# 16-head attentions: key chunks weighed two at a time instead of one at a time

## What was changed

After the scores of a chunk, nothing is weighed until three chunks are lagging; then two of them are weighed in steps that follow one another in the loop, where the kernel before weighed one. The time given to the second is that of the first plus the first one's share of the job. The "out" step (ScalarE's copy of a finished job's sums) follows directly on the last weighing of its job, one chunk of scores earlier than before.

```diff
             lagging.append(("weigh", n, c))
             if len(lagging) > LAG:
-                timed.append((n + done / total, lagging.pop(0)))
-                done += HG * job.width(c)
-                if n and c == LAG - 1:
-                    timed.append((n + done / total, ("out", n - 1, 0)))
+                for weigh in lagging[:PAIR]:
+                    timed.append((n + done / total, weigh))
+                    done += HG * job.width(c)
+                    if n and weigh[1:] == (n - 1, jobs[n - 1].chunks[-1]):
+                        timed.append((n + done / total, ("out", n - 1, 0)))
+                lagging = lagging[PAIR:]
     timed += [(last + 1.1, weigh) for weigh in lagging] + [(last + 1.5, ("out", last, 0))]
...
-LAG = 2
+LAG, PAIR = 2, 2
```

## The computation

```python
def _L0_attn_ref(x, Wq, Wk, Wv, Wo, bo):          # x (2, 1024, 128), H = 16
    q, k, v = split_heads(x @ Wq), split_heads(x @ Wk), split_heads(x @ Wv)
    scores = jnp.einsum('bhqd,bhkd->bhqk', q, k)
    scores = jnp.where(jnp.tril(jnp.ones((n, n), dtype=bool)), scores, -jnp.inf)
    attn = jax.nn.softmax(scores / np.sqrt(HD).astype(np.float32), axis=-1)
    ctx = jnp.einsum('bhqk,bhkd->bhqd', attn, v)
    return ctx.transpose(0, 2, 1, 3).reshape(b, n, D) @ Wo + bo

def _L0_ffn_ref(...):                              # first part
    scores = jnp.einsum('bhsk,bhtk->bhst', Q[..., :KPH], K) / math.sqrt(KPH)
    attn = jax.nn.softmax(scores, axis=-1)
    ao = jnp.einsum('bhst,bhtv->bhsv', attn, V)
    ...

x = _layernorm(x + _L0_attn_ref(...))
x = _layernorm(x + _L0_ffn_ref(...))
x = _layernorm(x + _L1_attn_ref(...))
x = _layernorm(x + _L1_ffn_ref(...))
```

## Baseline

| | |
|---|---|
| time before, median of 3 runs | 472.56 us (472.21 to 473.26) |
| profiled execution | 470.89 us, span 469.2 us on its slowest core |
| TensorE matmul busy over the span | 410.8 us (88%) |
| VectorE / ScalarE / GpSimd busy | 282.2 (60%) / 244.3 (52%) / 92.2 us (20%) |
| weighing, first to last matmul, both attentions | 44.3 to 283.1 us |
| weighing, TensorE busy | 61.3 us |
| exponentials, ScalarE busy | 112.6 us in 216 instructions, 50.0 us idle before them |
| score matmuls, TensorE busy | 79.8 us |
| matmuls of the max steps, TensorE busy | 87.6 us |

### Profiler output for the unedited kernel

How to read it: one execution, slowest core, us unless ns; L and a number is a source line. 1 busy time by engine, 2 the same in 40 slices (tenths; PEclk the granted TensorE clock), 3 DMA queues, 4 the chain that set the end, 5 groups by cost and what they waited for, 6 DMA issues and landing times. The chain is left out here.

```text
span 469.2 us, 7516 instructions; the slowest of 8 cores (464.7 to 469.2 us)
## 1 busy us (share of the span) xinstructions
PE 410.8 (88%) x2555; PEld 252.5 (54%) x2555; DVE 282.2 (60%) x736; ACT 244.3 (52%) x473; POOL 92.2 (20%) x136
## 2 busy tenths in 40 slices
PE   4879999999999998677899996978899889997992
PEld 2446556555545554344666563855564455544892
DVE  2379986869536611538777701645678978572533
ACT  1336475757677662533566773547384342324453
POOL 5181001121212421200000001304001475310000
PEclk9999999999999999998899999889799998999797
DMA  5101030100000000001116100972525000000000
GB/s 138 48 23 46 18 72 11 38 7 3 8 3 7 8 7 1 0 1 40 44 26 168 51 5 0 281 221 46 134 46 134 1 2 0 2 0 2 0 1 11
DMA packets 25721, 19.45 MB, mean 41 GB/s; under 512 B 11380, under 2 KB 22452, under 8 KB 25300
## 3 DMA queue, kind: packets, MB, share of 16 engines
q1 hardware_dynamic: 25252, 17.81, 14.9%
q0 software_dynamic: 432, 1.18, 0.8%
HBM read 11.75 MB, written 1.18 MB: 28 GB/s over the span
## 5 line engine op out<-in xcount | busy, mean ns | idle before, releaser
L551 ACT ACTIVATE attn_pr<-psum 128x512 f32<-128x512 f32 (+1 forms) x216 | 112.6, 587 | 50.0 <-PE psum L682 49.8
L610 DVE TENSOR_REDUCE attn_mx<-psum 128x1 f32<-128x512 f32 x128 | 82.7, 685 | 18.2 <-PE psum L670 17.7
L670 PE MATMUL psum<-kpad,qp 128*128 128x512 f32 (+3 forms) x256 | 87.6, 397 | 6.4 <-ACT qp L541 2.2
L682 PE MATMUL psum<-qp,kpad 128*128 128x256 f32 (+3 forms) x320 | 79.8, 336 | 1.8 <-ACT attn_pr L551 1.3
L606 DVE CUSTOM_DVE_ANT_0 psum<-psum,maskq_sb 128x128 f32<-128x128 f32 (+3 forms) x128 | 59.2, 520 | 28.1 <-PE psum L670 27.9
L670 PEld LDWEIGHTS psum<-kpad,qp 128*128 128x128 f32 x256 | 44.4, 192 | 47.0 <-issue 30.2
L682 PEld LDWEIGHTS psum<-qp,kpad 128*128 128x128 f32 x320 | 52.8, 190 | 23.9 <-ACT attn_pr L551 14.1
L695 PE MATMUL psum<-attn_pr,v 128*32 128x256 f32 (+3 forms) x640 | 61.3, 455 | 0.4 <-POOL attn_pr L508 0.2
L130 PE MATMUL psum<-maskq_sb 128*128 128x512 bf16 (+1 forms) x124 | 32.7, 417 | 6.0 <-PEq L67 3.9
L508 POOL TENSOR_SCALAR_AFFINE_SELECT attn_pr<-attn_pr 128x512 f32<-128x512 f32 x32 | 20.3, 634 | 81.4 <-ACT attn_pr L551 81.4
L1289 ACT ACTIVATE attn_p<-psum 128x512 f32<-128x512 f32 (+3 forms) x40 | 17.8, 468 | 31.0 <-PE psum L1405 30.9
(11 more groups left out here) (186 smaller groups left out, 635.6 us busy)
## 6 DMA issues: line engine op xcount, KB each, us to landing
ex_w<-in_w SPq DMA_DIRECT2D x44, 128.0 KB, 3.1
kpad<-attn_kc SPq DMA_DIRECT2D x52, 64.0 KB, 2.0
pick<-in_pick POOLq DMA_DIRECT2D x1, 1024.0 KB
attn_qa<-attn_qa SPq DMA_DIRECT2D x2, 512.0 KB, 4.2
attn_kb<-attn_ka SPq DMA_DIRECT2D x2, 512.0 KB, 4.6
attn_values<-attn_vs SPq DMA_DIRECT2D x2, 512.0 KB, 3.8
ex_w<-attn_values SPq DMA_DIRECT2D x2, 512.0 KB
ex_w<-in_x SPq DMA_DIRECT2D x2, 256.0 KB, 3.9
```

The source lines that it names most:

```text
L551: act.activation(pr[chunk_no[n, c] % RING][:, j:j + heads, a:a + w], tiles[at % TILES][:, 0:heads * w].rearrange("p (j q) -> p j q", q=w), ...
L610: last_read = dve.reduce_max(dst, w[:, 0:heads * keys].rearrange("p (j k) -> p j k", j=heads), AX.X, negate=True)
L670: last = pe.matmul(w[:, keys * h:keys * h + keys], qp[:, job.g, q:q + P], kpad[:, job.g, j + h, BANK * x:BANK * x + keys], start=True, sto ...
L682: last = pe.matmul(tiles[at % TILES][:, job.at(c, h)], kpad[:, job.g, j + h, P * c:P * c + P], qp[:, job.g, job.q0 + a:job.q0 + job.qw], s ...
```

## Measured

The kernel now needs 1.4% more time.

| | before | after |
|---|---|---|
| time, median | 472.56 us (472.21 to 473.26) | 478.99 us (477.88 to 479.19) |
| ratio | 1 | 1.0139, 95% interval 1.0121 to 1.0157 |
| profiled execution, span of its slowest core | 470.89, 469.2 us | 479.07, 477.0 us |
| TensorE matmul busy | 410.8 us (88%) | 415.8 us (87%) |
| causal attention, from the query copy that carries job 1's maxima to the copy of the last job's sums, median of 8 cores | 130.3 us | 133.7 us |

The kernel became 6.4 us slower. The two lengths in the last rows are read from ScalarE's timeline of each core, as the difference of two start times; they grew by 3.4 and 3.1 us, 6.5 us in sum, so all of the loss lies in the two attentions. Over the cores the causal length lies within 0.22 us in either kernel and the other within 0.8 us, less than the differences.

What follows compares the result with a forecast made beforehand. TensorE was taken to bound both attentions, ScalarE close behind. Bursts of score tiles cost about 6 us, less 1 to 1.5 us of saved switches: +4.5 us, 477.0 us, range 471.5 to 482.5.

Steps and rivals of the forecast that it cites:

- TensorE bounds, ScalarE is close behind: Both attentions: TensorE bounds, busy 19.89 of 20 us in the causal one; its weight loads already wait 8.8 us for exponentials.
- Pairs hardly touch, so few switches are saved: Weighings in both attentions: max steps mostly fall between two; some 6 to 8 pairs touch, saving 1.5 to 2 us at best.
- A burst of eight wide tiles loses 0.7 us, about 6 us in the causal attention, less 1 to 1.5 us of switches: Causal attention: score tile 8 waits for exponential 5, two bursts in each of four jobs; net +4.5 us after saved switches.
- Bursts of four tiles in the 256-query jobs fit three banks and lose nothing: Jobs of 256 queries: four score tiles, 2.4 us of exponentials, fit the three banks, so no loss.
- The other side: Both attentions: more pairs touch or ScalarE's slack swallows bursts; 16 pairs at 0.25 us give 468.5 us; faster given 0.20.

## Review

### Why the prediction was right on the direction and wrong on one attention

The change was forecast to cost 4.5 us, to 477.0 us; it cost 6.4 us, to 478.99 us. The total came out nearer than its parts, which is luck: the causal attention lost 1.1 us less than forecast, and the other, put at nothing, lost 3.1 us.

**Main cause.** Two weighings in a row keep TensorE from making scores for so long that ScalarE, which takes their exponentials, runs out of tiles. Then the scores of two chunks come at once, and as there are only three banks for score tiles, TensorE waits for ScalarE to free each next one. The idle time of the score matmuls' weight loads that ended on an exponential rose from 14.1 to 19.3 us. Two pairs of runs show this to be the cause: with four banks for score tiles (and three for the other work) in both kernels, pairs made the attentions 0.7 us longer instead of 6.5 us, and with the exponentials cut to a quarter in both kernels, pairs made the causal attention 1.1 us shorter and the other no longer.

**TensorE bounds, ScalarE is close behind.** Right: with the exponentials cut to a quarter and chunks weighed singly, the two attentions of 187.7 us became only 5.2 us shorter. It is the premise of the rest.

**Pairs hardly touch, so few switches are saved.** Right: between two weighings of a pair in the causal attention lie up to three max steps, in the other one. By the order of the steps, 12 of the 40 pairs touch, where 4 neighbouring weighings touched before, so 8 stretches of weighings are saved, as the 6 to 8 of the forecast said. The price of a switch was put at up to 0.25 us for entry and exit; with all pairs made to touch, a pair of the 256-query jobs took 3.34 us instead of 3.65 us, 0.31 us less. The order was as said, the price somewhat higher.

**A burst of eight wide tiles loses 0.7 us, about 6 us in the causal attention, less 1 to 1.5 us of switches.** Right in kind, with 3.4 us measured where 4.5 us were forecast. From one copy of the query rows with their maxima to the next, on the profiled cores, the four long jobs grew by 0.85, 1.08, 1.41 and 0.93 us, 4.3 us in sum, and the time from there to the end of the attention, with the short jobs and the pairs that touch, shrank by 0.7 us. Two inputs were wrong. Exponentials were taken as 608 ns apart, their mean length, but four of them take 2.07 us and start about 0.48 us apart, since their records overlap. And ScalarE was put at 1.4 us idle during a pair, while it stood idle for 2.68 us before the burst of eight tiles that was looked at. A part of the waits is in another place than assumed: single chunks already lost a little per four tiles, and copies of ScalarE's other work fall into the burst, one of them ahead of a wait of 0.79 us.

**Bursts of four tiles in the 256-query jobs fit three banks and lose nothing.** This is the step that failed. That attention grew by 3.1 us, half of the loss. The step set four tiles, 2.4 us of exponentials, against three banks without asking when each bank comes free. But ScalarE had run dry: it stood idle for 1.31 us until the first tile of the burst reached it, and its exponential ended about 1.0 us after TensorE had begun that tile, while TensorE was ready for the fourth after about 0.9 us. So the fourth tile waits for the first exponential; the second half of the burst took 0.74 us instead of 0.47 us, and the pair 3.65 us instead of twice 1.7 us. Here four tiles do not fit three banks, even where ScalarE has slack. With four banks the pair took 3.39 us, and pairs made that attention only 0.2 us longer than single chunks did.

**The other side.** The way to a faster kernel, 16 pairs of weighings that touch and save 0.25 us each, did not come about. Even with all of them touching the kernel took 476.4 us, a ratio of 1.008 to the kernel before.

The Trainium skill, "Perfetto Trace Analysis", Optimization Strategy, says that a gap which repeats for a stretch on the engine that should be saturated can mean too little SBUF or PSUM for the next tile. The trace agrees: the 0.20 us gap of the score matmuls' weight load comes back after seven of the 16 pairs of the 256-query jobs, and with one bank more it is gone. The Trainium skill, "TensorEngine Tiling (Array Packing)", Key Properties, says that a change of tiling mode drains TensorE; the trace agrees as far as the change has a price, with 0.33 us instead of 0.23 us from a matmul of 512 columns to the next step on either side of a weighing.

### What to carry to other kernels

Grouping the work of the bound engine saves its switches, but it also groups the work it hands on. Count how many tiles come in one burst, not only the average load: a burst longer than the ring of banks can make the producer wait for a consumer that has just run dry, even if that consumer has slack on average. And where a list of steps is sorted by computed times, look at the sorted order: a pair in the loop isn't a pair in the queue.

### What the runs showed of the hardware

A weighing of 256 queries takes 0.57 us from its start to the next step, two in one row 1.00 us. A matmul of 512 columns is followed after 0.23 us by another full one, but after 0.33 us where a weighing stands before or after it, and after 0.43 us where one stands on both sides (252.22 to 252.65 us in the changed kernel). Exponentials of 128 x 512 that follow one another without idle time mostly start 0.47 to 0.50 us apart, although each is shown as about 0.6 us long.
